# A graph layer on eight cores: the half of the nodes with low numbers gathered first

### What is the reference?

```python
A = adj + eye(4096)                      # adj: 4096 x 4096 of 0 and 1, float32
deg = A.sum(axis=1)
dinv = where(deg > 0, rsqrt(deg), 0.0)
A = A * dinv[:, None] * dinv[None, :]
h = maximum(layernorm(x), 0.0)           # x: 4096 x 256
R, D = h[:2048] @ weightr, h[2048:] @ weightd
out = A @ concatenate([R, D]) + bias
return x + leaky_relu(out, 0.01)
```

### What was edited?

Nodes under 2048 are gathered as the first half (12 tiles), and those from 2048 on as the second (12 tiles, with two more among the direct ones); the 256 densest are still the last two tiles. The lag of scales is kept to tile 19 instead of 13. The direct tiles are turned and weighed right behind the column sums, before the first tile is added, instead of between the adds from tile 4 on. The work on the core's own nodes comes one to three tiles earlier, `spread` is made by pairs, and the last tile's three parts are summed by VectorE alone, ScalarE alone, and both.

```diff
+DENSE_TILES = 2
+FIRST = HALF - DENSE_TILES
+DIRECT_HALF = (1, 1, 0, 0)
-LAGGING = 6
+LAGGING = 9
-LAST_ACT = [768, 512, 256]
-DEG_ROW_AT = 2
-OWN_DEGREES_AT = 4
-OWN_ROOT_AT = 5
-SCALE_OWN_AT = 6
-DINV_ROW_AT = 9
-SPREAD_AFTER = 3
-OWN_ADDS_AFTER = (4, 6, 16, 18)
-TURN_AFTER = 4
+LAST_ACT = [0, 1280, 256]
+DEG_ROW_AT = 1
+OWN_DEGREES_AT = 2
+OWN_ROOT_AT = 3
+SCALE_OWN_AT = 3
+SPREAD_AFTER = 0
+OWN_ADDS_AFTER = (2, 4, 13, 14)
+DINV_ROW_AT = 6
-WEIGH_FIRST_AFTER = 15
+WEIGH_FIRST_AFTER = 13
...
-                n, odd = divmod(t - TURN_AFTER - 6, 2)
-                if not odd and 0 <= n - 1 < len(DIRECT):
+                n = t - DEG_ROW_AT
+                if 1 <= n <= len(DIRECT):
                     copy_weighed(n - 1)
-                if not odd and 0 <= n < len(DIRECT):
+                if 0 <= n < len(DIRECT):
                     copy_turned(n)
...
-                mark(rectify(t))
-                add_eps(t).then_inc(dve_taken, 1)
+                rectify(t).then_inc(dve_taken, 1)
...
+                mark(nc.vector.tensor_scalar(spread[:, s], meanvar[:, s, 1], EPS, None, ALU.add))
...
                 if half == 0:
-                    dve.wait_ge(tile_added, HALF)
+                    dve.wait_ge(tile_added, FIRST)
...
-            sum_last(0)
+            sum_last(0, LAST)
             scale_direct(2)
             add_direct_sums(LAST)
-            sum_last(1)
-            add_last_sums(1)
-            sum_last(2)
-            add_last_sums(2)
+            sum_last(2, LAST + 1)
+            add_last_sums()
...
-                half = t // HALF
-                first, last = t % HALF == 0, t in (HALF - 1, DIRECT[0] - 1)
+                half = t // FIRST
+                first, last = t % FIRST == 0, t in (FIRST - 1, DIRECT[0] - 1)
...
             turn_own_degrees()
+            pe.wait_ge(own_inverse_ready, 1)
+            for n in range(len(DIRECT)):
+                turn_direct(n)
+                weigh_direct(n)
...
-                n, odd = divmod(t - TURN_AFTER, 2)
-                if not odd and 0 <= n - 1 < len(DIRECT):
-                    weigh_direct(n - 1)
-                if not odd and 0 <= n < len(DIRECT):
-                    turn_direct(n)
...
-    return np.concatenate([dealt(others[half:], HALF), dealt(others[held:half], HALF - DENSE_TILES),
+    return np.concatenate([dealt(others[held:half], FIRST), dealt(others[half:], HALF),
                            others[:held][::-1]])
```

More of the change, by code:

```diff
@@ L28 @@
 DIRECT = tuple(range(OTHERS - 4, OTHERS))
-DENSE_TILES = 2
+DIRECT_HALF = (1, 1, 0, 0)
 PAIRS = DIRECT[0] // 2
@@ L112, in build_program @@
         spread = sb("spread", [P, OTHERS])
-        sum_act = sb("sum_act", [P, OTHERS + 2])
-        sum_dve = sb("sum_dve", [P, OTHERS + 2])
+        sum_act = sb("sum_act", [P, OTHERS + 1])
+        sum_dve = sb("sum_dve", [P, OTHERS + 1])
         degree = sb("degree", [P, OTHERS])
@@ L282, in sum_last @@
                 a = LAST_PARTS[n][0]
-                sum_columns(LAST, a, a + LAST_ACT[n], LAST + n)
+                sum_columns(LAST, a, a + LAST_ACT[n], LAST + n - 1)
             def take_roots(count, t0, t1):
@@ L471, in scale_direct, with sum_last, add_last_sums @@
                                         ALU.mult).then_inc(direct_ready, 1)
-            def sum_last(n):
+            def sum_last(n, at):
                 dve.wait_ge(got_last[n], 16)
                 a, b = LAST_PARTS[n]
[L476 to L480, removed]
+                sum_columns(LAST, a + LAST_ACT[n], b, at)
+            def add_last_sums():
+                s, more = slice(LAST, LAST + 1), slice(LAST + 1, LAST + 2)
+                dve.wait_ge(act_summed, LAST + 2)
                 dve.wait_ge(dve_step, steps[0])
-                step(nc.vector.scalar_tensor_tensor(out=degree[:, s], in0=sum_dve[:, LAST + n:LAST + n + 1],
-                                                    scalar=degree[:, s], in1=sum_act[:, LAST + n:LAST + n + 1],
-                                                    op0=ALU.add, op1=ALU.add))
+                step(nc.vector.scalar_tensor_tensor(out=degree[:, s], in0=sum_dve[:, more], scalar=degree[:, s],
+                                                    in1=sum_act[:, more], op0=ALU.add, op1=ALU.add))
             def add_self_loops():
@@ L633, in spread_dinv @@
                 pe.wait_ge(dinv_diag_ready, OWN_TILES)
+                pe.wait_ge(weighed_copied, len(DIRECT))
                 pe.matmul(list_ps[:], ones[:], dinv_diag[:].rearrange("p o n -> p (o n)"), start=True,
@@ L674, in weigh_direct @@
                 for k in range(KC):
-                    ins = pe.matmul(weighed_block, relu_turned[:, k * P:(k + 1) * P], w_sb[:, 1, k, :],
+                    ins = pe.matmul(weighed_block, relu_turned[:, k * P:(k + 1) * P], w_sb[:, DIRECT_HALF[n], k, :],
                                     start=(k == 0), stop=(k == KC - 1))
@@ L726, in own_nodes @@
 def own_nodes(core):
-    own = np.flatnonzero(owner() == core)
-    return np.concatenate([own[OWN // 2:], own[:OWN // 2]])
+    return np.flatnonzero(owner() == core)
 def dealt(nodes, tiles):
@@ L749 @@
     x, adj = np.ascontiguousarray(x), np.ascontiguousarray(adj)
-    weights = np.stack([np.asarray(L0_gnn_weightd), np.asarray(L0_gnn_weightr)])
+    weights = np.stack([np.asarray(L0_gnn_weightr), np.asarray(L0_gnn_weightd)])
     weights = np.ascontiguousarray(weights.reshape(2, KC, P, C).transpose(2, 0, 1, 3))
```

### What does the profiler show before the change?

One profiled execution on the slowest core, in us unless ns is written; L12 is line 12 of the kernel. 1 busy time (PEld: TensorE's weight loads), 2 busy tenths in 40 slices (PEclk: granted clock), 3 DMA queues, 4 the chain that ended last, 5 costly groups with the idle time before them and its releaser, 6 DMA issues.

```text
span 155.9 us, 1269 instructions; the slowest of 8 cores (151.9 to 155.9 us)
## 1 busy us (share of the span) xinstructions
PE 109.4 (70%) x290; PEld 47.8 (31%) x290; DVE 114.3 (73%) x359; ACT 86.0 (55%) x120; POOL 48.9 (31%) x45
## 2 busy tenths in 40 slices
PE   0001999999933066559899629949999998799550
PEld 0000111111103032214364315334455442368330
DVE  0599699991899575999996265712898977698864
ACT  8994000000758474967997185690096967737330
POOL 7993000671016222207742211220205372000021
PEclk9999999999997559999999996978999999999998
DMA  4999999999999999986899999999999999961003
GB/s 114 267 301 313 334 347 324 366 348 335 315 344 353 326 326 335 344 290 250 315 304 317 308 357 335 353 348 371 304 335 337 346 318 324 329 284 81 3 0 135
DMA packets 6281, 45.74 MB, mean 293 GB/s; under 512 B 2252, under 2 KB 2509, under 8 KB 3207
## 3 DMA queue, kind: packets, MB, share of 16 engines
q0 software_dynamic: 4256, 35.18, 65.7%
q1 hardware_dynamic: 2018, 10.49, 20.9%
HBM read 71.83 MB, written 0.52 MB: 464 GB/s over the span
## 4 chain that ended last, share of the span: by engine, by line
DMA 47%; DVE 23%; ACT 15%; issue 7%; PE 3%; SPq 2%; POOL 1%; POOLq 0%; DVEq 0%
DMA slots<-table,fetch 32%; DMA adjT<-columns 14%; ACT slots L274 10%; DVE slots L377 5%; ACT g L295 3%; DVE z_sb L536 2%; PE z_ps L618 2%; SPq L209 2%; DVE stats L391 1%; DVE own_rows L599 1%; PE list_ps L675 1%; DVE g L383 1%; ACT root L287 1%; POOL slots L247 1%; DVE adjT L542 1%
## 5 line engine op out<-in xcount | busy, mean ns | idle before, releaser
L274 ACT ACTIVATE slots<-slots 128x2176 f32<-128x2176 f32 (+4 forms) x30 | 54.6, 1821 | 42.8 <-DMA slots<-table,fetch 41.6
L618 PE MATMUL z_ps<-adjT,g 128*128 128x512 f32 x96 | 47.9, 642 | 17.6 <-ACT g L295 17.6
L247 POOL DMA_INDIRECT slots<-table,fetch x24 | 27.1, 1127 | 73.1 <-ACT slots L274 32.3
L609 PE MATMUL deg_ps<-adjT,ones 128*1 128x512 f32 x64 | 29.2, 619 | 14.9 <-DMA adjT<-columns 14.9
L377 DVE SCALAR_TENSOR_TENSOR slots<-slots 128x960 f32<-128x960 f32 (+4 forms) x30 | 33.7, 1123 | 0.4 <-DMA slots<-direct_rows,fetch 0.3
L618 PEld LDWEIGHTS z_ps<-adjT,g 128*128 128x128 f32 x96 | 18.8, 205 | 41.0 <-ACT g L295 22.3
L391 DVE BATCH_NORM_STATS2 stats<-slots 128x6 f32<-128x256 f32 x24 | 10.2, 423 | 14.6 <-DMA slots<-table,fetch 14.6
L609 PEld LDWEIGHTS deg_ps<-adjT,ones 128*1 128x1 f32 x64 | 5.5, 86 | 37.7 <-issue 37.7
L368 DVE TENSOR_REDUCE most<-adjT 128x4 f32<-128x2048 f32 x7 | 16.0, 2280 | 1.4 <-DMA adjT<-columns 1.4
L295 ACT ACTIVATE g<-g,c 128x256 f32<-128x256 f32 x24 | 10.8, 497 | 4.9 <-DVE c L419 4.9
L287 ACT ACTIVATE root<-inverse 128x2 f32<-128x2 f32 (+1 forms) x16 | 3.1, 194 | 15.1 <-DVE inverse L402 9.4
(11 more groups left out here) (81 smaller groups left out, 111.5 us busy)
## 6 DMA issues: line engine op xcount, KB each, us to landing
adjT<-columns SPq DMA_DIRECT2D x7, 1024.0 KB, 19.5
adjT<-own_columns SPq DMA_DIRECT2D x1, 1024.0 KB, 9.5
xs<-x_own SPq DMA_DIRECT2D x1, 512.0 KB, 4.7
direct<-x_direct SPq DMA_DIRECT2D x1, 512.0 KB, 6.7
w_sb<-weights SPq DMA_DIRECT2D x1, 512.0 KB
slots<-table,fetch POOLq DMA_INDIRECT x24, 18.2
out<-own_rows SPq DMA_DIRECT2D x1, 256.0 KB, 2.1
out<-own_rows SPq DMA_DIRECT2D x2, 128.0 KB, 1.9
```

The source lines that it names most:

```text
L247: nc.gpsimd.indirect_dma_start(out=slots[:, t % RING, :], out_offset=None, in_=table[:, :], in_offset=at, bounds_check=DIRECT[0] * P - 1, ...
L274: nc.scalar.activation(cols, cols, ACT.Copy, accum_out=sum_act[:, at:at + 1]).then_inc(act_summed, 1)
L609: ins = pe.matmul(colsum_ps, ones[:, 0:1], adjT[:, t, :], start=(first and t == t0), stop=(last and t == t1 - 1))
L618: ins = pe.matmul(z_ps[:, half, k, :], g[:, t % BUFS, k * P:(k + 1) * P], adjT[:, t, :], start=first, stop=last)
```

### How long did it take before?

| | |
|---|---|
| time, median of 3 runs | 158.7 us (157.84 to 160.3) |
| the profiled execution's own time | 157.7 us |
| its span, slowest core | 155.9 us (eight cores: 151.9 to 155.9) |
| VectorE busy | 114.3 us (73%) |
| TensorE busy | 109.4 us (70%) |
| ScalarE busy | 86.0 us (55%) |
| GpSimd busy | 48.9 us (31%) |
| DMA | 45.74 MB, mean 293 GB/s |
| chain that ended last | DMA 47%, VectorE 23%, ScalarE 15% |

### Did it help?

Slower: a run takes 2.3% more time than it did.

The changed kernel takes 162.36 us (median of 10 runs, 160.99 to 163.54) where the kernel before takes 158.79 us (10 runs on the same chip). The ratio is 1.0234, with a 95% interval of 1.0185 to 1.0284: slower by 2.3%. The profiled execution took 161.6 us; its slowest core, core 3, has a span of 159.8 us.

The account below looks back on a forecast made before the run. The prediction took the DMA engines to bound the kernel where the change acts. Dip, wait at tile 16 and tail summed to 158.7 - 1.8 - 0.5 - 0.5 = 155.9 us, range 153.2 to 158.8 us.

Parts of the forecast that it names:

- The DMA engines bound the kernel: Where the change acts: DMA moves 45.74 MB, busy 90% or more from the fourth slice to the thirty-fourth, but one dip.
- the bytes do not change: Transfers of the whole kernel: the bytes that the DMA engines move were to stay the same after the change.
- The sum: Whole kernel: three gains taken off the time before, 158.7 - 1.8 - 0.5 - 0.5 = 155.9 us.
- The dip in the DMA at 62 to 74 us: DMA slices at 8, 6, 8 tenths, a gather having waited 4.76 us for VectorE; most closes, 1.5 to 2 us.
- VectorE's wait for the first half's sum at tile 16: GpSimd idle 7.45 us before the issue at 112.04 us; removing it is worth perhaps 0.5 us, as six tiles queued.
- The tail: Last tile: VectorE's middle sum (0.56 us) and one addition (0.22 us) go, ScalarE's middle sum grows; net about 0.5 us.
- The strongest way to the other side: ScalarE, copying direct tiles, frees slots late; last sparse tiles outpace VectorE; two DMA dips, about 162 us (over 2% slower: 0.08).
- A chance of 0.08: Final time: chance given to slower by over 2%, beside 0.51 for within 2% and 0.41 for faster by over 2%.

### Why was the prediction wrong?

The main cause of the slowdown is the order of the nodes: gathering the denser half first and the sparse half second, with nothing else changed, took 166.36 us against 161.41 us, a ratio of 1.0303 (1.0224 to 1.0381); the whole change took 162.36 against 158.79 us, 1.0234 (1.0185 to 1.0284). Each tile costs VectorE, ScalarE and TensorE the same work however few rows it gathers: ScalarE's sum of 2176 columns took 2.02 us and VectorE's of 1920 took 1.14 us in a first tile of sparse nodes and in one of dense nodes alike. With full tiles first the DMA engines are full and the compute engines have time to spare: at 50 to 78 us VectorE was busy 17.8 us on the slowest core instead of 22.5. Tile 12 starts at 93.5 us instead of 79.1. Then twelve tiles of quick transfer but full work are left, at 3.3 us each, and VectorE's read of the second half's sum, which starts the closing stage, comes at 139.5 us instead of 133.5 (medians of the cores).

In that stretch two limits stand side by side. Leaving out half of the columns that ScalarE and VectorE sum in tiles 12 to 23 gained nothing (ratio to before 1.0242); leaving out half of TensorE's adds in tiles 13 to 22 gained 0.8% (1.0155), which is not clear of noise; leaving out both took it to 0.9945 (0.9889 to 1.0001). With less to sum VectorE waited 0.2 to 5.3 us for TensorE at the end of that stretch; with less for TensorE to add it waited at most 0.2 us. With both left out it came to that read 3.5 to 5.7 us earlier, on the four cores that can be compared. This shows that the compute engines hold the second half, and not the transfers, which all three left as they were.

Point by point:

- "The DMA engines bound the kernel": true of the kernel before, and the step that failed is to carry it through to the end of the changed one: "the bytes do not change" stood for no cost, and the new order of the tiles was in the sum at nothing. The sum took gains of transfer off the final time, as if the DMA stayed the limit. It stopped being that at about 92 us: the mean DMA share there fell from 1.004 to 0.927, and from 0.975 to 0.940 at 106 to 134 us.
- The dip in the DMA at 62 to 74 us would close for 1.5 to 2 us, by the fuller tiles and by the earlier work on the core's own nodes: it closed. The share at 50 to 78 us rose from 0.924 to 1.001, which is 2.2 us of transfer. The fuller tiles do it by themselves (1.000 with the order alone changed); the earlier own work in the old order left 0.941. The gain was given back by 134 us: 0.2, 1.1 and 1.0 us in the stretches behind, and none of it reached the end.
- VectorE's wait for the first half's sum at tile 16 would go, worth 0.5 us: it went; the read of that sum started without a wait for TensorE, where it had waited 3.6 to 6.2 us. It came at 108.8 us instead of 101.6 all the same, so it brought nothing.
- The tail would be 0.5 us shorter, from the new split of the last tile's sums: from the second half's read to the end it took 18.4 us instead of 18.8 on the slowest cores, and 18.4 to 18.5 instead of 18.8 to 21.3 on all eight. The size was met on the slowest cores, but not by the terms given: one sum (0.56 us) and one addition (0.22 us) went and ScalarE's middle sum grew from 0.63 to 1.25 us, which nets 0.16 us if all lie on one path; what part the split has is not shown, as ScalarE's waits for the last transfers (0.35 to 1.23 us a tile or part) went as well. It could not make up for a read that was 6 us late in the median and 4.3 us on the slowest cores.
- The strongest way to the other side named the sparse tiles that come faster than VectorE takes them, and 162 us by two shortfalls of transfer of 2 to 3 us; the time was 162.36. Half of its mechanism was right: one shortfall came, of 2.3 us from 78 to 134 us. That the number was met is partly luck, as the 6 us by which the second half was late were made by the pace of the engines. The other half, ScalarE held up by the turned tiles from tile 1 on, was there as an idle time of 5.61 us on the slowest core, but the DMA queues were full over it (share 1.001), and with the direct tiles put back between the adds the ratio was 1.0196 against 1.0234, no clear difference. TensorE's row of adds, the second of the two limits, was not in it at all. A chance of 0.08 was too small for a way that the rows of before already bore out: from tile 7 to 12 VectorE took sparse tiles at 2.7 us each with next to no wait for transfers ((79.1 - 65.6) / 5), and late in the run its scales and reads come on top.
- The lag to tile 19 was not priced. With it put back to tile 13 the ratio is 1.0137 (1.0083 to 1.0192), so it costs perhaps 1% in the new order; the intervals touch, and the exact size stays open. In the old order it made no difference that can be measured (1.0175 with it, 1.0180 without).

The losses do not add up, since each hides another. With the order alone put back the changed kernel still took 1.0175 (1.0100 to 1.0250) of the kernel before, because a second cause then shows. In the old order the direct tiles ahead of the adds drain the DMA at 50 to 78 us (mean share 0.82) and take the kernel from 0.9932 to 1.0180: ScalarE waits 3.9 to 6.7 us for the first turned tile and frees no slot meanwhile, the hold-up that the prediction named in its strongest way to the other side. In the new order ScalarE waits as long, and the fuller tiles cover it. With the order, the lag and that block all as before, the rest of the change is faster than the kernel before: 0.9932 (0.9891 to 0.9974).

The Trainium skill, page "Perfetto Trace Analysis", section "Optimization Strategy", says that a kernel can have several regimes with different most-contended engines, and that interleaving the regimes may help. The traces agree on the first: the kernel before took its tiles at 3.35 us each up to tile 12 and 4.1 us from there, the changed one at 4.4 and 3.3 us, first with compute engines that had time to spare and then with DMA engines that had. No run here mixes dense and sparse tiles, so what interleaving would gain is not shown.

### What carries over to other kernels?

When tiles differ in bytes but not in work, their order decides which resource is left with the remainder: add up, from any point on, what each engine still has to do, not only what the DMA has. A gain in transfer time counts only as long as transfers set the end; ask what the next limit is, and how near. Where lightening one engine changes nothing, lighten the other too before you conclude that neither is the limit. And where putting back the main cause brings nothing back, look for a part that was harmless only beside it.

### What did the runs show of the hardware?

TensorE's busy share was a poor guide to what its work costs: on the slowest core it was without a gap from 108.23 to 142.10 us, yet 8.6 us less of adds brought 0.8%, not clear of noise. The reason here was a second group of engines, VectorE and ScalarE, that came to the end of the stretch within 2 us of it. The Trainium skill, page "Perfetto Trace Analysis", section "Identifying the Most-Contended Engine", says that matmul busy time is no good measure of how close a kernel is to its roofline, as matmuls are pipelined; no run here tests that reason.

TensorE's granted clock fell behind some of its waits and not behind others of nearly the same length. Eight matmuls of 128x512 took 3.70 us at the full 2.4 GHz, but 6.52 us on core 3 after it had waited 3.46 us for `g`, where the granted clock was 0.50 from 108 to 112 us, the level of 1.2 GHz. On core 5, whose granted clock stayed at 1.00 there, the same eight took 3.70 us behind a wait of 3.13 us:

```profile
109.72 3.70 PE L615 MATMUL z_ps<-adjT,g 128*128 128x512 f32 x8 [3.13 <-ACT g L296]
```

So one such gap cost between nothing and 2.8 us, at the head of the row of adds that ends last.
